# An attention and mixture-of-experts kernel: another order of TensorE's small products, y laid out by slots, and smaller transfers of x1 and the residual

**Profiler page.** One profiled execution on the slowest core, in us unless ns is written; L12 is line 12 of the kernel. 1 busy time (PEld: TensorE's weight loads), 2 busy tenths in 40 slices (PEclk: granted clock), 3 DMA queues, 4 the chain that ended last, 5 costly groups with the idle time before them and its releaser, 6 DMA issues.

```text
span 497.8 us, 14932 instructions
## 1 busy us (share of the span) xinstructions
PE 466.5 (94%) x6574; PEld 435.6 (87%) x6574; DVE 296.9 (60%) x655; ACT 217.1 (44%) x416; POOL 101.4 (20%) x79
## 2 busy tenths in 40 slices
PE   5998868899989999989899999999999999999997
PEld 4997767799888999988879899988998899988997
DVE  6678867665486665876654464465734756436321
ACT  2665425534466351542240453436343472524531
POOL 2037223421133320141027011030200301011000
PEclk9999988979998999999899999999999999999999
DMA  8421141210441002120140401040012200130011
GB/s 270 162 61 54 65 150 66 66 65 3 150 150 66 3 3 103 72 87 3 63 193 1 169 1 42 37 177 0 0 42 91 120 0 0 42 126 0 1 43 42
DMA packets 9270, 34.75 MB, mean 70 GB/s; under 512 B 1664, under 2 KB 1920, under 8 KB 7040
## 3 DMA queue, kind: packets, MB, share of 16 engines
q1 hardware_dynamic: 8784, 33.15, 18.3%
q10 hardware_dynamic: 432, 0.79, 0.4%
HBM read 25.54 MB, written 8.39 MB: 68 GB/s over the span
## 4 chain that ended last, share of the span: by engine, by line
PE 89%; issue 4%; DVE 4%; ACT 1%; DMA 1%; POOL 0%; DVEq 0%; ACTq 0%
PE bank L290 69%; PE bank L360 6%; PE bank L399 3%; PE bank L390 3%; PE bank L375 3%; PE bank L300 1%; PE bank L470 1%; PE bank L339 1%; DVE pm L779 1%; DMA xin<-xa 1%; PE bank L415 1%; DVE xin L758 1%; ACT kexp L589 0%; DVE ln_st L745 0%; DVE kT L768 0%
## 5 line engine op out<-in xcount | busy, mean ns | idle before, releaser
L589 ACT ACTIVATE vexp<-bank 64x256 f32<-64x256 f32 x64 | 24.2, 379 | 67.2 <-PE bank L290 66.6
L670 ACT ACTIVATE sil<-bank,s1b 128x512 f32<-128x512 f32 x32 | 22.0, 688 | 68.2 <-PE bank L290 68.2
L290 PE MATMUL bank<-x2hi,sw_lo 128*128 128x512 f32 x128 | 51.0, 398 | 0.0
L290 PE MATMUL bank<-x2hi,sw_hi 128*128 128x512 f32 x128 | 50.9, 398 | 0.0
L685 ACT ACTIVATE xres<-bank,r1b 128x256 f32<-128x256 f32 x64 | 26.7, 468 | 55.6 <-PE bank L290 55.6
L290 PE MATMUL bank<-x2lo,sw_hi 128*128 128x512 f32 x128 | 50.2, 392 | 0.0
L946 DVE SCALAR_TENSOR_TENSOR gf<-bank,s3b,sil 128x512 f32<-128x512 f32 x32 | 23.9, 748 | 38.9 <-PE bank L290 38.9
L779 DVE TENSOR_TENSOR pm<-bank,msk 128x512 f32<-128x512 f32 x64 | 39.6, 679 | 3.8 <-PE bank L360 3.7
L360 PE MATMUL bank<-qT,keo 32*128 32x64 f32 x1024 | 35.5, 278 | 4.7 <-issue 4.7
L360 PEld LDWEIGHTS bank<-qT,keo 32*128 32x128 f32 x1024 | 32.4, 190 | 7.2 <-issue 5.4
L290 PE MATMUL bank<-xhi,wqkv_hi 128*128 128x256 f32 x128 | 37.3, 291 | 1.5 <-DVE state L795 1.5
(11 more groups left out here) (119 smaller groups left out, 1303.6 us busy)
## 6 DMA issues: line engine op xcount, KB each, us to landing
xin<-xa SPq DMA_DIRECT2D x16, 256.0 KB, 2.9
w_raw<-w SPq DMA_DIRECT2D x8, 512.0 KB, 4.0
xres<-xs SPq DMA_DIRECT2D x4, 1024.0 KB, 4.8
x_scratch<-xres SPq DMA_DIRECT2D x4, 1024.0 KB, 4.6
xl<-x_scratch SPq DMA_DIRECT2D x4, 1024.0 KB, 5.6
xr<-x_scratch SPq DMA_DIRECT2D x4, 1024.0 KB, 5.1
out<-xr SPq DMA_DIRECT2D x8, 512.0 KB, 2.6
sw_raw<-sw SPq DMA_DIRECT2D x3, 512.0 KB, 4.5
```

The costliest lines, as they stand in the source:

```text
L290: mm = nc.tensor.matmul(o, w[c][l], x[c][r], start=first and c == 0 and j == 0, stop=last and c == n - 1 and j == 2)
L589: cp = nc.scalar.activation(dst[64 * h2:64 * h2 + 64, :, f, :, h2, :], src[64 * f:64 * f + 64, :, :, h2, :], ACT.Copy)
L670: nc.scalar.activation(sil[i % 2][:], h1_bank[i % 2][:], ACT.Silu, bias=s1b[:, m:m + 1]).then_inc(sil_ready, 1)
```

**Starting point.**

| | before |
|---|---|
| median of 3 runs | 500.23 us (495.65 to 501.4) |
| the profiled execution | 499.69 us |
| its span in the profile | 497.8 us |
| granted TensorE clock, share of full | 0.979 |
| TensorE busy (PE) | 466.5 us, 94% |
| VectorE busy (DVE) | 296.9 us, 60% |
| ScalarE busy (ACT) | 217.1 us, 44% |
| GpSimd busy (POOL) | 101.4 us, 20% |
| chain that ended last | PE 89%, issue 4%, DVE 4%, ACT 1%, DMA 1% |

**Task.**

```python
# x = x + attn(layernorm(x))
q = (x @ W_q.T).reshape(b, t, h, dh)          # k and v alike
decay = jnp.where(diff >= 0, gammas[:, None, None] ** pow_, 0.0)
attn = jnp.einsum('bihd,bjhd->bhij', q, k) * decay[None] / scale
y = jnp.einsum('bhij,bjhd->bihd', attn, v)
yn = (y - mean) / jnp.sqrt(var + EPS)         # mean, var over axes (1, 3)
return (yn.reshape(b, t, dm) * gn_weight + gn_bias) @ W_o.T
# x = x + ffn(layernorm(x))
shared = jax.nn.silu(xf @ sw1 + sb1) * (xf @ sw3 + sb3) @ sw2 + sb2
exp_ids = (tok * PRIME + k * HASH_OFF) % E    # for k in 0, 1
h = jax.nn.gelu(jnp.einsum('enc,ech->enh', xs, w1) + b1[:, None, :], approximate=False)
y = jnp.einsum('enh,ehc->enc', h, w2) + b2[:, None, :]
return (shared + out / TOPK) / (N_SHARED + 1)
```

**Patch.** The order of TensorE's work in `step` changes: the state sums stand behind K's projection, the products with the state behind Q's, those with the scores ahead of V's projection and the transposes of the second next part; only the scores stay at the end of the step. V's projection and the state sums use bank a, the transposes and Q's projection bank b. ScalarE's and VectorE's orders follow. y's high and low parts are stored as slots of 128 tokens instead of in the order of the tokens, and its bank is read accordingly. The residual is loaded in four transfers of 256 KB instead of one of 1,024 KB, and x1 is stored in four, each as soon as its two slots stand. The start loads and splits the weights in the order K, Q, V.

```diff
--- before.py
+++ after.py
@@ -121,12 +121,12 @@
             pm = [sb_1(f"pm{p}", [P, CPS * GROUPS, CH]) for p in range(PAIRS)]
             yhi, ylo = [None] * 2, [None] * 2
             for i in range(2):
-                yhi[i] = sb_1(f"yhi{i}", [P, GROUPS, T], F32R)
+                yhi[i] = sb_1(f"yhi{i}", [P, GROUPS, NE, P], F32R)
                 if i:
 
                     with nc.sbuf_tensor("slot_scratch", [P, 2, D], F32) as slot_scratch:
                         pass
-                ylo[i] = sb_1(f"ylo{i}", [P, GROUPS, T], F32R)
+                ylo[i] = sb_1(f"ylo{i}", [P, GROUPS, NE, P], F32R)
             wo_raw = sb_1("wo_raw", [P, CB, D])
             wo_hi = sb_1("wo_hi", [P, CB, D], F32R)
             wo_lo = sb_1("wo_lo", [P, CB, D], F32R)
@@ -149,6 +149,10 @@
 
         def const(name):
             return msk[:, slice(*MASK_COLS[name])]
+
+        def slots_of_y():
+
+            return y_bank[:].rearrange("p (g n s) -> p g s n", g=GROUPS, s=NE)
 
         def expert_buffer(e):
             return 3 if e == NE - 1 else e % 3
@@ -212,14 +216,19 @@
                 src = (sw1, sw3, w1, w1, w1, w1, sw2, w2, w2, w2, w2)[i]
                 sp.dma_start(w.raw[:, at], src[:, at]).then_inc(ffn_landed[i], 16)
 
-            def store_x1(b):
-                sp.wait_ge(x1_ready, (b + 1) * 4)
-                sp.dma_start(x1_dram[b], xres[:]).then_inc(x1_stored, 16)
+            def store_x1(b, half):
+
+                for j in (2 * half, 2 * half + 1):
+                    sp.wait_ge(x1_ready, b * 4 + (j + 1))
+                    at = slice(2 * j, 2 * j + 2)
+                    sp.dma_start(x1_dram[b].rearrange("p (s d) -> p s d", s=NE)[:, at, :], xres[:, at, :]).then_inc(x1_stored, 16)
 
             def next_xres(b):
                 if b:
-                    sp.wait_ge(x1_stored, b * 16)
-                sp.dma_start(xres[:], xs[b]).then_inc(xres_landed, 16)
+                    sp.wait_ge(x1_stored, b * 64)
+                for j in range(4):
+                    at = slice(2 * j, 2 * j + 2)
+                    sp.dma_start(xres[:, at, :], xs[b].rearrange("p (s d) -> p s d", s=NE)[:, at, :]).then_inc(xres_landed, 16)
 
             def store(b):
                 for half in range(2):
...
@@ -294,17 +309,18 @@
             def transpose_x(h):
                 pe.wait_ge(xn_ready, h + 1)
                 if h:
-                    pe.wait_ge(v_copied, h)
+                    pe.wait_ge(qT_ready, h)
                 for c in range(CB):
                     for t in range(TILES):
-                        mm = nc.tensor.transpose(a_bank[:, c * SUPER + t * P:c * SUPER + (t + 1) * P],
+                        mm = nc.tensor.transpose(b_bank[:, c * SUPER + t * P:c * SUPER + (t + 1) * P],
                                                  xin[h % NSUP][:, t, c * P:(c + 1) * P], ident)
                 mm.then_inc(t_done, 1)
 
             def project_v(h):
-                pe.wait_ge(xlo_ready, h + 1)
                 if h == 0:
-                    pe.wait_ge(wlo_ready, 1)
+                    pe.wait_ge(wlo_ready, 3)
+                else:
+                    pe.wait_ge(s_ready, h)
                 for t in range(TILES):
                     w = [(xhi[:, c, t * P:(t + 1) * P], xlo[:, c, t * P:(t + 1) * P]) for c in range(CB)]
                     mm = split_product(a_bank[:, t * D:(t + 1) * D], w, [(wqkv_split.hi[:, 2, c, :], wqkv_split.lo[:, 2, c, :]) for c in range(CB)])
@@ -318,17 +334,16 @@
                 mm.then_inc(done, 1)
 
             def project_k(h):
+                pe.wait_ge(xlo_ready, h + 1)
                 if h == 0:
-                    pe.wait_ge(wlo_ready, 2)
+                    pe.wait_ge(wlo_ready, 1)
                 else:
                     pe.wait_ge(kexp_copied, h)
                 project_channels(c_bank, 1, k_done)
 
             def project_q(h):
                 if h == 0:
-                    pe.wait_ge(wlo_ready, 3)
-                else:
-                    pe.wait_ge(s_ready, h)
+                    pe.wait_ge(wlo_ready, 2)
                 project_channels(b_bank, 0, q_done)
 
             def k_by_tokens(h):
@@ -365,14 +380,13 @@
 
                 pe.wait_ge(kexp_copied, h + 1)
                 pe.wait_ge(v_copied, h + 1)
-                pe.wait_ge(qT_ready, h + 1)
                 for c in range(CPS):
                     n = 2 - c % 2
                     for g in range(GROUPS):
                         o = (g * CPS + c) * 32
                         for p in range(PAIRS):
                             r = g * PAIRS + p
-                            mm = nc.tensor.matmul(b_bank[32 * p:32 * p + 32, o:o + n * 32].rearrange("p (n e) -> p n e", n=n),
+                            mm = nc.tensor.matmul(a_bank[32 * p:32 * p + 32, o:o + n * 32].rearrange("p (n e) -> p n e", n=n),
                                                   kexp[:, c, r, :], vexp[h % 2][:, c, r, :].unsqueeze(1).broadcast_to([P, n, 32]),
                                                   start=(c == 0 and g == 0), stop=True, skip_group_check=True)
                 mm.then_inc(s_done, 1)
@@ -420,29 +434,28 @@
                     pe.wait_ge(ylo_ready, (b + 1) * NSUP)
                     pe.wait_ge(wolo_ready, b + 1)
                 for i in range(2):
-                    hi, lo = (y[b % 2][:].rearrange("p g (n s) -> p g s n", s=NE) for y in (yhi, ylo))
-                    w = [(hi[:, c, 2 * j + i], lo[:, c, 2 * j + i]) for c in range(CB)]
+                    w = [(yhi[b % 2][:, c, 2 * j + i, :], ylo[b % 2][:, c, 2 * j + i, :]) for c in range(CB)]
                     mm = split_product(bank[:, i * D:(i + 1) * D], w, [(wo_hi[:, c, :], wo_lo[:, c, :]) for c in range(CB)])
                 mm.then_inc(o_done, 1)
 
             def step(h):
                 b, s = h // NSUP, h % NSUP
                 if h + 1 < PARTS:
-                    project_v(h + 1)
-                    if b and s == 0:
-                        pe.wait_ge(pm_ready, h * PAIRS + 1)
-                        head_means(b - 1, p_bank[0])
                     project_k(h + 1)
+                state_sums(h)
+                if b and s == 0:
+                    pe.wait_ge(pm_ready, h * PAIRS + 1)
+                    head_means(b - 1, p_bank[0])
+                if h + 1 < PARTS:
                     project_q(h + 1)
+                from_state(h)
+                if h + 1 < PARTS:
                     k_by_tokens(h + 1)
-                    if b and s == 0:
-                        head_vars(b - 1, p_bank[0])
-                    if h + 2 < PARTS:
-                        transpose_x(h + 2)
                 else:
                     transpose_x2(0, 0)
-                    pe.wait_ge(s_ready, PARTS)
                     transpose_x2(0, 1)
+                if b and s == 0:
+                    head_vars(b - 1, p_bank[0])
                 if b and s == 1:
                     pe.wait_ge(pm_ready, h * PAIRS + 2)
                     output_bias(b - 1, p_bank[1])
@@ -453,11 +466,12 @@
                 if h + 1 == PARTS:
                     transpose_x2(0, 2)
                     transpose_x2(0, 3)
-                from_state(h)
                 from_scores(h)
                 if h + 1 < PARTS:
+                    project_v(h + 1)
+                    if h + 2 < PARTS:
+                        transpose_x(h + 2)
                     scores(h + 1)
-                    state_sums(h + 1)
 
             def transpose_x2(b, j):
 
@@ -542,13 +556,12 @@
             pe.wait_ge(msk_landed, 16)
             transpose_x(0)
             warm_up(WARM_UP[1])
-            project_v(0)
             project_k(0)
             project_q(0)
+            project_v(0)
             k_by_tokens(0)
             transpose_x(1)
             scores(0)
-            state_sums(0)
             for h in range(PARTS):
                 step(h)
             pe.wait_ge(c2_landed, 48)
...
@@ -610,8 +623,8 @@
                 act.wait_ge(y_done, h + 1)
                 if b > 1:
                     act.wait_ge(o_done, (b - 1) * 4)
-                nc.scalar.activation(yhi[b % 2][:, :, s * SUPER:(s + 1) * SUPER], y_bank[:].rearrange("p (g i) -> p g i", g=GROUPS),
-                                     ACT.Copy).then_inc(yhi_ready, 1)
+                n = SUPER // NE
+                nc.scalar.activation(yhi[b % 2][:, :, :, s * n:(s + 1) * n], slots_of_y(), ACT.Copy).then_inc(yhi_ready, 1)
 
             def high_wo(b):
                 act.wait_ge(gn_a, b + 1)
@@ -640,17 +653,18 @@
                 if b and s == 1:
                     high_wo(b - 1)
                 if h + 1 < PARTS:
-                    copy_v(h + 1)
                     spread_k(h + 1)
                     copy_k(h + 1)
-                    if h + 2 < PARTS:
-                        high_x(h + 2)
                 else:
                     for j in range(4):
                         high_x2(0, j)
                 if b and s == 1:
                     copy_bias(b - 1, p_bank[1])
                 high_y(h)
```

(81 more changed lines are left out.)

**Effect.** Run time went down by 6.0%.

The changed kernel took 469.41 us (median of 4 runs, 468.64 to 470.04) and the kernel before 500.47 us. The ratio is 0.9397 with a 95% interval of 0.9335 to 0.9459: faster by 31.1 us. The profiled execution took 468.64 us, its span is 466.9 us; the granted clock is 0.985 where it was 0.979.

What follows compares the result with a forecast made beforehand. The prediction took TensorE to bound the kernel, busy for 466.5 of 497.8 us. Its sum was 500.2 - 22.6 (layout) - 11 (order) - 1 (wait for the state) = 465.6 us, given as 466, between 457 and 479.

Steps and rivals of the forecast that it cites:

- The layout: Output projection's weight loads of y: contiguous by slot, eight pairs of output pieces save 2.82 us apiece, 22.6 us.
- The order: TensorE's run of 256 small products, broken up by projections: two thirds of 16.9 us idle time go, 11 us.
- The waits for VectorE: The projections' wait for the state, 1.5 us, goes or moves: 1 us saved.
- The transfers: Smaller transfers of x1 and the residual touch nothing that the end waits for: 0.
- The danger: Ahead of K's projection, 2.7 us exposed in each of 15 steps adds 41 us, giving 507 us; small chance.

**Why the prediction was right, and where its steps missed.**

The prediction was 466 us within 457 to 479, faster with a chance of 0.95; the kernel took 469.41 us where it had taken 500.47.

The main cause is the layout of y. The output projection reads y as weights, and with a stride of eight values one weight load took 0.34 us and a product started every 0.24 us; laid out by slots it takes 0.19 us, and 24 products take 2.87 us instead of 5.80. The layout alone, in the old order, brought the kernel from 498.97 to 480.61 us. The second cause is the order: with 256 small products in a row TensorE stood idle for 17.4 us with nothing to wait for; in the new order that is 1.4 us. The order alone brought it from 498.97 to 486.35 us.

- **The layout, forecast at 22.6 us.** The mechanism was right and the price per pair of output pieces too (2.82 us forecast, 2.93 measured). As a change of the kernel's time it was sized too high: it gave 18.4 us alone in the old order, and 18.4 us again in the new order with the old transfers (486.35 to 467.94 us). The prediction took all other work of TensorE, its clock and its waits as unchanged, and they were not. In the old order TensorE was busy 452.4 us with the new layout, 14.1 less than before and not 22.6: the granted clock of that profile was 0.961 of full where it had been 0.979, and two runs with 0.979 and 0.978 took 478.48 and 477.0 us against 482.8 us with 0.96. In the new order the faster products made TensorE wait 2.3 us for VectorE's residual in the last step but one, which the slow products had covered, and do part of that step at the low clock; in the whole change the clock there is 0.57 from 210 to 220 us, and the 64 scores take 3.4 us instead of 1.94. Whether this is all of the missing 4 us is not shown.
- **The order, forecast at 11 us out of 16.9.** The net was right (12.6 us alone), its parts were not. Nearly all of that idle time went, not two thirds: moving two of the four groups of small products in the old kernel was enough to bring it from 17.4 to 0.7 us and the time to 487.6 us.
- **The waits for VectorE, forecast to shrink by 1 us.** This is the step that failed in its sign: they grew, from 10.4 to 16.9 us. The new order leaves TensorE less to do between what it needs from VectorE. A part is where the low part of the output weights is written: at the end of a step it keeps the scores' masking waiting. Written earlier in the step, the kernel took 465.36 us, beside 469.04 us on the same chip for a variant as fast as the changed kernel. Another part, in the last step but one, did not come back by a change of VectorE's order: with the residual put ahead of x1's statistics, one wait of 2.3 us went, another grew from 1.7 to 6.2 us, and the time was 469.04 us, that of the changed kernel.
- **The transfers, forecast at nothing.** Right: with them undone the changed kernel took 467.94 us against 469.41, the other way if at all and within the spread of the runs.
- **The danger, 41 us of waits ahead of K's projection.** It was mostly covered: of 16 steps two wait for x's low part, 4.2 us together. The work that covers it in a plain step, V's projection, transposes and scores, is 4.0 us (1.62, 0.44 and 1.94), where 3.4 was counted.

Together: 21.3 us of busy time and 9.6 us of idle time, against 22.6 and 12 forecast, is 3.7 us less, and that is about what lies between 466 and the measured 469.41 us. That the idle time came out so near was luck in part: 16.0 us of it went where 11 were counted, and 6.5 us of new waits came where 1 was to go, two misses that take most of each other back.

What stays open is what was late in the long run of small products. That the idle time needs the long run is shown by the kernel with the run broken up. That instructions came late is inferred from the places: all 14 in the kernel before lie two, three or five times 127 products apart, to within one, which is 256 instructions with the weight loads and a few others. The arrival of the instructions themselves is on no record.

**What to carry to other kernels.**

Look at the weight loads beside the products: where a load takes longer than others of its shape, see whether the operand is read with a stride. It can be cheaper to put the stride where the operand is written from PSUM, if ScalarE and VectorE read it there at no cost as here. Put large products between groups of small ones, and judge such an order by TensorE's idle time with nothing to wait for. Then count each engine's idle time by its cause before and after: what one cause gives up, the next engine may take, and TensorE's clock with it.

**What the runs showed of the hardware.**

- TensorE's granted clock fell behind idle time and stayed low past it, though not behind every idle stretch. In the kernel before it is 1.00 from 30 to 68 us, with 6.2 us of these 38 idle. Then it is 0.79 from 68 to 76 us, behind 4.04 us of idle time, 0.57 from 84 to 88 behind 2.42, and 0.72 from 96 to 108 behind 1.99, and 1.00 between. Over 70 to 110 us that is 0.83: a third of these 40 us at 1.2 GHz and not at 2.4. In the changed kernel it is 0.57 from 210 to 220 us, behind a wait of 2.3 us. At the lower level 64 scores took 3.4 us, at the full one 1.94.
- Idle time with nothing to wait for came back by the count of instructions. In the kernel before all 14 such places lie two, three or five times 127 products apart, to within one, and the longest, 4.04 us, stands behind 247 small products in a row. With at most 128 in a row 0.7 us of it was left.
- A short operation of VectorE took longer while GpSimd did a long one. In the changed kernel a pair of carries of the state, which read and write SBUF only, took 1.86 us instead of 0.39, in the timelines of VectorE and GpSimd:

```profile
120.97 1.86 DVE L814 TENSOR_SCALAR state<-state,msk 128x32 f32<-128x32 f32 x2
```

```profile
120.27 2.39 POOL L1079 TENSOR_TENSOR w_lo<-w_raw,w_hi 128x1024 fp32r<-128x1024 f32 x1 [10.12 <-ACT w_hi L649]
```

They end at 122.83 us, just behind GpSimd's 122.66. The Trainium skill, page "SBUF — State Buffer", section "Who interferes with whom", says that the two engines share one pair of ports, and that the one which takes it first holds it for its whole instruction while the other waits; the trace agrees. There are twelve pairs of carries. Four began well inside one of GpSimd's 2.39 us products and took 0.78, 0.96, 1.86 and 1.90 us, each ending 0.2 to 0.4 us behind it; the other eight took 0.39. The two long ones lie on the chain that ended last.
